# 250 extra bf16 products on TensorE, in front of 42 steps of a four-layer transformer kernel

**Profiler page.** The page is one execution under the profiler, slowest core; times in us unless marked ns, Lnnn a source line. Parts: engine busy times, 40 slices in busy tenths (PEclk is TensorE's granted clock), DMA queues, the critical chain, the costliest instruction groups (busy, mean ns, idle before and its releaser), DMA issues.

```text
span 274.7 us, 4520 instructions; the slowest of 8 cores (268.7 to 274.7 us)
## 1 busy us (share of the span) xinstructions
PE 225.9 (82%) x1683; PEld 171.8 (63%) x1684; DVE 180.0 (66%) x421; ACT 127.1 (46%) x236; POOL 55.5 (20%) x70
## 2 busy tenths in 40 slices
PE   2599995899798689999697988999994977665764
PEld 0455763578364578888586765888783756532553
DVE  3689876865866880375467667535668494789981
ACT  2141044148632376255577223436494554556532
POOL 5014024530041531021200024032104000241000
PEclk9999999799799999999997577999999596555867
DMA  6995647049970791070700003022002000000001
GB/s 134 243 305 223 166 62 251 0 165 280 245 248 7 233 281 66 0 230 1 230 2 0 2 5 80 5 76 76 2 1 79 0 2 2 0 0 1 11 27 41
DMA packets 6807, 25.99 MB, mean 95 GB/s; under 512 B 1185, under 2 KB 1833, under 8 KB 5482
## 3 DMA queue, kind: packets, MB, share of 16 engines
q1 hardware_dynamic: 6562, 25.47, 31.3%
q0 software_dynamic: 224, 0.23, 0.5%
HBM read 24.95 MB, written 0.75 MB: 94 GB/s over the span
## 4 chain that ended last, share of the span: by engine, by line
PE 56%; DVE 19%; issue 13%; POOL 6%; ACT 3%; DMA 1%; SPq 0%; DVEq 0%; POOLq 0%
PE bankY L428 12%; PE bankD L428 11%; PE bankS L606 8%; PE bankT L428 6%; PE bankT L571 5%; PE bankY L580 4%; DVE xm L905 3%; PE bankS L563 3%; POOL rstd L873 3%; POOL xs L881 2%; DVE probs L1109 2%; DVE peak L1106 1%; PE bankD L485 1%; DMA xs<-in_x 1%; DVE probs L1125 1%
## 5 line engine op out<-in xcount | busy, mean ns | idle before, releaser
L571 PE MATMUL bankT<-squares,probs 128*128 128x128 f32 x96 | 18.2, 325 | 7.0 <-ACT probs L758 4.1
L881 POOL TENSOR_TENSOR xs<-xs,mod 128x512 f32<-128x512 f32 x14 | 18.7, 1334 | 23.9 <-DVE xm L905 12.1
L873 POOL TENSOR_TENSOR rstd<-var_eps,minus_half 128x2 f32<-128x2 f32 x16 | 12.4, 776 | 53.8 <-DVE var_eps L998 53.8
L758 ACT ACTIVATE probs<-probs 128x512 f32<-128x512 f32 x24 | 14.9, 626 | 17.0 <-DVE probs L1109 16.8
L580 PEld LDWEIGHTS bankY<-v_heads,probs_t 128*64 128x64 f32 x384 | 15.9, 165 | 6.9 <-issue 4.7
L580 PE MATMUL bankY<-v_heads,probs_t 128*64 128x34 f32 x384 | 18.5, 251 | 1.7 <-DVE xm L1118 1.7
L571 PEld LDWEIGHTS bankT<-squares,probs 128*128 128x128 f32 x96 | 13.0, 167 | 10.0 <-issue 5.6
L428 PE MATMUL bankY<-w_att,x_t 128*128 128x256 f32 x64 | 16.5, 403 | 1.6 <-issue 1.6
L485 PE MATMUL bankD<-squares,xm 128*128 128x128 f32 x40 | 6.7, 292 | 13.0 <-DVE xm L905 5.8
L695 ACT COPY x_t<-bankD 128x512 f32<-128x512 f32 x10 | 5.8, 585 | 23.4 <-PE bankD L485 17.5
L764 ACT COPY probs_t<-bankT 128x512 f32<-128x512 f32 x24 | 13.7, 576 | 6.2 <-PE bankT L571 6.2
(11 more groups left out here) (205 smaller groups left out, 554.3 us busy)
## 6 DMA issues: line engine op xcount, KB each, us to landing
mod<-mods SPq DMA_DIRECT2D x14, 512.0 KB, 5.9
region<-in_raw SPq DMA_DIRECT2D x4, 1024.0 KB, 13.9
w<-in_w SPq DMA_DIRECT2D x2, 1024.0 KB, 9.5
mlp<-in_w SPq DMA_DIRECT2D x2, 1024.0 KB, 9.1
w_att<-in_w_att SPq DMA_DIRECT2D x6, 256.0 KB, 9.7
region<-in_w_mod SPq DMA_DIRECT2D x1, 1536.0 KB, 13.9
mlp<-in_w_mod SPq DMA_DIRECT2D x1, 1536.0 KB, 17.4
w_att<-in_w_att SPq DMA_DIRECT2D x2, 768.0 KB, 15.3
```

Of the source, the lines that this page charges most:

```text
L571: ins = nc.tensor.transpose(o[:, c * P:(c + 1) * P], probs[s][:, i % 2, c * P:(c + 1) * P], ident)
L758: nc.scalar.activation(probs[s][:, i % 2, :], probs[s][:, i % 2, :], ACT.Exp).then_inc(probs_ready[s], 1)
L873: nc.gpsimd.tensor_tensor(rstd[s][:, :], var_eps[s][:, :], minus_half[:, :], ALU.pow).then_inc(rstd_ready[s], 1)
L881: nc.gpsimd.tensor_tensor(xs[s][:, :, :], xs[s][:, :, :], mod[s][h][:, 3:4, :].to_broadcast([P, TT, D]), ALU.add).then_inc(bias_added[s], 1)
```

**Starting point.**

| what | value |
|---|---|
| time, median of two runs | 277.29 us (275.62 to 278.97) |
| the profiled execution | 276.48 us |
| its slowest core's span, first to last instruction | 274.7 us (core 4) |
| spans of the eight cores | 268.7 to 274.7 us |
| PE busy on that core | 225.9 us, 82% of the span |
| DVE, ACT, POOL busy | 180.0, 127.1, 55.5 us |
| mean granted TensorE clock, by core | 0.880 to 0.911 |

**Task.**

```python
def _L0_cond_ref(x, emb, gate_msa, ...):          # linear attention, 16 heads
    xn = layer_norm(x, norm_g, norm_b)
    q, k, v = xn @ Wq + bq, xn @ Wk + bk, xn @ Wv + bv
    q = softmax(q, axis=-1); k = softmax(k, axis=1)
    y = einsum(q, einsum(k, v))
    h = layer_norm(y, sn_g, sn_b) * (1.0 + scale) + shift
    return x + gate_msa * (silu(h) @ out_W + out_b)

def _L1_cond_ref(x, c, ...):                      # and _L2_cond_ref, in the same form
    xm = _modulate(_ln(x), sh_msa, sc_msa)
    w = softmax(einsum('bqhc,bkhc->bhqk', q / DH, k), axis=-1)
    x = x + g_msa * (einsum('bhqk,bkhc->bqhc', w, v) @ Wo + bo)
    xm2 = _modulate(_ln(x), sh_mlp, sc_mlp)
    return x + g_mlp * (gelu(xm2 @ W1 + b1) @ W2 + b2)

def _L3_cond_ref(x, c, ...):                      # the same with rmsnorm and bitlinear
    def bitlinear(x, w, b):
        return act_quant(x) @ weight_quant(w).T + b
...
```

**Patch.** A table `SPARE` gives a number of extra products for 42 steps. PE issues them after it has waited for the step's bank and before it waits for the step's data. Each multiplies a 128 x 128 bf16 matrix with a 128 x 256 one, both of them the bits of `ones` read as bf16, into the first 256 columns of the bank that the step is about to write. The step's own first product starts the bank anew, so nothing of it stays. There are 20 such products in layer 0, 51 in layer 1, 41 in layer 2 and 138 in layer 3. No other engine's program is touched, and nothing is removed.

```diff
+SPARE = {(0, 0, "YB", 0): 3, (1, 0, "Y0", 0): 2, (0, 0, "XU", 0): 3, (0, 0, "O", 0): 8, (1, 0, "XU", 0): 4, (0, 1, "S", 0): 2, (1, 1, "Q", 0): 3,
+         (0, 1, "PV", 0): 6, (0, 1, "PV", 1): 2, (1, 1, "O", 0): 8, (0, 1, "YT", 0): 14, (0, 1, "O", 0): 9, (1, 1, "M1", 0): 7,
+         (1, 2, "Q", 0): 9, (1, 2, "S", 0): 8, (0, 2, "S", 0): 7, (0, 2, "T", 0): 3, (0, 2, "T", 1): 3, (0, 2, "T", 3): 3,
+         (0, 2, "PV", 3): 2, (1, 2, "XU", 0): 6, (1, 3, "K", 0): 2, (1, 3, "T", 1): 2, (1, 3, "PV", 0): 3, (0, 3, "XT", 0): 18,
+         (1, 3, "T", 3): 2, (0, 3, "S", 0): 2, (1, 3, "PV", 3): 2, (0, 3, "T", 0): 20, (1, 3, "YT", 0): 14, (0, 3, "YT", 0): 18,
+         (0, 3, "SCO", 0): 6, (1, 3, "XU", 0): 1, (0, 3, "XU", 0): 3, (1, 3, "F1", 3): 3, (1, 3, "HT", 1): 12, (0, 3, "F1", 3): 4,
+         (0, 3, "HT", 1): 11, (1, 3, "HT", 2): 7, (1, 3, "HT", 3): 2, (0, 3, "HT", 2): 5, (0, 3, "F2", 1): 1}
...
+                ones_bf16 = ones[:, :].bitcast(BF16)
                 for s, l, stage, i in STEPS:
...
                     if stage != "M2":
                         o = bank(s, l, stage, i)
+                    for _ in range(SPARE.get((s, l, stage, i), 0)):
+
+                        nc.tensor.matmul(o[:, 0:2 * P], ones_bf16[:, 0:P], ones_bf16, start=True, stop=True)
```

**After the run.** The kernel now needs 3.5% less time.

The changed kernel takes 267.0 us (median of 11 runs) against 277.09 us before (10 runs). The ratio is 0.9652, with a 95% interval of 0.9605 to 0.9699. The forecast was 269.7 us in a range of 264 to 276. The profiled execution took 266.1 us.

A forecast was written before the change was run, and what follows sets the result against it. PE's pace was taken as the bound, though not everywhere, slowed by half clock. On core 2, gains of 10.2 us less costs of 4.8 gave 267.1 us; plus 1.8, 268.9; median 0.3% higher, 269.7 us, range 264 to 276.

The forecast's parts named there:

- layers 0 and 1, spares: Products added in layers 0 and 1: core 2 forecast 1.35 us later, the rest falling into existing waits.
- XT(0,2) to T(0,2,0), the seven in front of S: Layer 2, stream 0: seven products before S were to delay S, its exponential and T by 0.77 us.
- T(0,2,0) to PV(0,2,3), and on to M1: Layer 2's attention: full clock gains 6.0 us, from 16.98 to 11.0; products before T and PV cost 0.33 and 0.24.
- XT(0,3) to YT(0,3): Layer 3 up to YT: full clock gains 2.5 us to S and 1.7 us onward; products cost 1.09 us.
- YT(0,3) to F1: Layer 3: no gain expected, 12.5 us as before, since DVE is busy for 11.3 us of it.
- F1 to the last F2: End of layer 3: no clock gain (it could be 2 us); products cost 1.0 us, between 0 and 4.5.
- A: Rival, chance 0.16: the clock falls in layer 2's attention all the same, the 6.0 us are lost, 275.7 us.
- C: Rival, chance 0.07: spares don't keep the clock up and are paid at half clock, about 289 us.
- the gain of XT to S: Start of layer 3: 9.32 us of half clock at 0.27 each, a gain of 2.5 us on core 2.
- Rival B: Chance 0.09: the clock holds but spares are not hidden, another 9.5 us, 279.2 us in all.
- The slowest core: Whole kernel: core 2 was to become slowest, ending at 267.1 us, with core 4 ending below it.
- Rival D: Chance 0.02: dense work lowers all cores' clock, first in the MLP; about 300 us at half clock.

**Why the prediction came out as it did.**

By its own terms, on core 2:

| term | forecast | measured |
|---|---|---|
| layers 0 and 1, spares | +1.35 | about +0.55 |
| XT(0,2) to T(0,2,0), the seven in front of S | +0.77 | +0.05 |
| T(0,2,0) to PV(0,2,3), and on to M1 | -6.0 + 0.57 | -4.88 - 0.32 |
| XT(0,3) to YT(0,3) | -4.2 + 1.09 | -4.32 |
| YT(0,3) to F1 | 0 | +0.08 |
| F1 to the last F2 | +1.0 | +2.21 |

**The mechanism held.** The full clock came back in layer 2's attention and in layer 3 up to YT on all cores; the fall was at the XU wait, as said; the half clock between YT and F1 cost nothing before and so nothing was gained (12.53 and 12.61 us). Layer 2's or layer 3's products alone bring each its own part. Rivals A and C fell with that, and the mean clocks, 0.980 to 0.987, lie at or above the upper end of the 0.95 to 0.98 named.

**The price held.** 14 spares in front of layer 1's YT, core 2, with the turn behind them, O's nine and XU:

```profile
90.59 1.69 PE L486 MATMUL bankD<-ones 128*128 128x256 bf16 x14
92.12 0.60 PE L509 MATMUL bankD<-squares,xm 128*128 128x128 f32 x4
...
92.70 1.14 PE L486 MATMUL bankY<-ones 128*128 128x256 bf16 x9
...
95.65 0.63 PE L499 MATMUL bankD<-squares,xm 128*128 128x128 f32 x4
```

They start at 90.59 and the next product at 92.12: 1.53 us, 0.11 each. XU stands without a bracket, where core 5 had waited 1.77 us: the wait has taken the 23 products.

**What was mis-sized.** First, the costs of layers 0 to 2: 2.1 us forecast, about 0.6 measured (0.25 of it is YB's and Y0's, ahead of XU(0,0)). Of the seven in front of S(0,2,0) it was said that they delay S, its exponential and T; instead the wait of 1.05 us in front of stream 1's T, just behind, shrank to 0.18 and T(0,2,0)'s from 0.70 to 0.33. Stream 1's T on core 2, before and after:

```profile
147.26 0.66 PE L571 MATMUL bankT<-squares,probs 128*128 128x128 f32 x4 [1.05 <-ACT probs_t L764]
...
145.24 0.66 PE L585 MATMUL bankT<-squares,probs 128*128 128x128 f32 x4 [0.18 <-ACT probs_t L778]
```

The prediction followed one stream and missed the wait of the other one next to it. Second, the gain of XT to S, forecast 2.5 and measured 3.28 with the spares in it. It was drawn as a straight line through core 2 and core 6, 0.27 us for each microsecond of half clock; the last 3.1 us that core 6 still had were worth 7.61 - 6.04 = 1.57 us, 0.5 each. These 3.1 us lie at the start of the stretch, where PE has no wait at either clock; behind them core 6 was at the full clock already, and 1.01 us of it went into a wait in front of S. A microsecond of half clock is worth more where PE runs without a wait, and two points do not show that. Third, F1 to F2, +2.21 against +1.0, though inside the bounds of 0 to 4.5 (which count 41 products in front of F1 and HT; the table has 44): the waits of F2 were counted as cover for products ahead of HT, and they hang on HT. The first two lowered the time by more than the third raised it. Rival B is the reverse of the first, and fell except in this stretch.

**The slowest core** was to be core 2. It was not: the spans now differ by 2.7 us, and from XU(0,0) on the eight cores lie within 219.5 to 221.3 us. What is left between them is mostly the start. The measured median lies 2.7 us under the forecast; of the profiled core 2's distance of 3.7 us (263.4 against 267.1) the start, its spares left out, makes 2.6 and the terms above 1.1. So most of that distance is luck: the forecast had no term for the start.

**Rival D** was dismissed with the sentence that the trace disagrees with the rule of the Trainium skill ("TensorE: Matmul & The Clock Gate", Part 1, "Seeing it yourself"). For the trace before and after it does: 33.80 us at 1.00. But on two other chips the level of 0.81 is there, in the dense stretches and costs up to 4 us in each MLP, 37.02 against 33.77 us, with spares and without them. The rule's 13/16 is 0.8125, so the level agrees; the rule lets the whole die fall while the load lasts, where in the run without the tail's spares cores 0 and 1 had 15.2 us of it and cores 2 and 3, on the same die, 30.4 us, and the measurement decides. The reason given, the 1.00 in the earlier trace rows, could speak only for that chip; the estimate of 7 us for a stretch wholly at that level was an upper bound, as only part of the stretch runs at it.

**What to carry to other kernels.**

A stretch that waits often can be worth filling with products that nobody reads, if the same stretch, read on cores at two clocks, shows what the clock is worth there. Put them before the data wait of the step whose wait is to be filled, count what one costs (here 0.11 us at the full clock) against that wait, and ask of every wait taken as cover whether it hangs on the instruction that the filler delays: then it is none. Taking away the 45 products in front of F1, HT and F2 and putting 67 into the waits of XU and F2 was worth another 3.8 us.

**What was not expected of the hardware.**

- A granted clock of 0.81 in dense MLP stretches on two of three chips in the experiments: layer 1's took 35 to 38 us there on most cores, layer 2's 43 to 45 us, instead of 33.8 and 41.7. It comes in spells that neighbouring cores share, and cores 0 and 5 of one execution differ.
- The fall to half is not settled by the length of a wait. At the same instructions of layer 2, cores without any spare in layers 0 to 2 stayed full twice and fell six times; behind a wait of 3.12 us products ran at full clock, behind one of 1.36 us at half.
- In the last stretch, with its products in the waits of XU and F2 alone, 3 us at half made no difference (17.25 us on cores with and without).
